# A second feed-forward over tokens sorted by expert, in place of all experts over all tokens

**Profile.** How to read it: one execution, slowest core, us unless ns; L and a number is a source line. 1 busy time by engine, 2 the same in 40 slices (tenths; PEclk the granted TensorE clock), 3 DMA queues, 4 the chain that set the end, 5 groups by cost and what they waited for, 6 DMA issues and landing times.

```text
span 1083.5 us, 17979 instructions
## 1 busy us (share of the span) xinstructions
PE 961.3 (89%) x6128; PEld 464.6 (43%) x6135; DVE 749.5 (69%) x1554; ACT 562.8 (52%) x621; POOL 354.1 (33%) x744
## 2 busy tenths in 40 slices
PE   5799999999999875799857889999999889999996
PEld 3222223223223543599724333333333335666664
DVE  7689999999997687244445977777778225654456
ACT  4479889888987322122216035455655665322232
POOL 2164345345335300478815013333333431000000
PEclk9599999999999998899955689999999989999999
DMA  5201101100200412267535221122201300001001
GB/s 199 98 2 44 45 1 44 44 24 19 83 1 2 137 29 54 61 160 189 97 88 199 94 90 46 50 86 90 73 17 44 104 2 1 1 15 44 1 1 40
DMA packets 49837, 65.45 MB, mean 60 GB/s; under 512 B 7800, under 2 KB 37848, under 8 KB 46296
## 3 DMA queue, kind: packets, MB, share of 16 engines
q1 hardware_dynamic: 43280, 58.63, 17.4%
q0 software_dynamic: 5632, 4.46, 2.9%
q10 hardware_dynamic: 864, 1.57, 0.4%
HBM read 51.74 MB, written 12.91 MB: 60 GB/s over the span
## 4 chain that ended last, share of the span: by engine, by line
PE 62%; DVE 23%; issue 7%; ACT 4%; DMA 2%; POOL 1%; DVEq 0%; SPq 0%; ACTq 0%
PE causal_ps L1243 10%; PE acc_ps L769 9%; DVE mx L518 6%; PE acc_ps L1111 6%; PE tail_ps L1057 5%; PE tail_ps L1258 5%; DVE R L1609 4%; PE causal_ps L1094 4%; PE causal_ps L967 3%; DVE tails L1615 3%; PE causal_ps L731 3%; PE tail_ps L967 2%; PE acc_ps L977 2%; PE causal_ps L742 2%; ACT EX L1476 2%
## 5 line engine op out<-in xcount | busy, mean ns | idle before, releaser
L1476 ACT ACTIVATE EX<-causal_ps 128x1024 f32<-128x1024 f32 (+1 forms) x160 | 147.0, 938 | 146.7 <-PE causal_ps L1094 145.5
L518 DVE TENSOR_REDUCE mx<-tail_ps 128x1 f32<-128x512 f32 x266 | 157.4, 633 | 39.2 <-PE tail_ps L1060 21.4
L1335 ACT ACTIVATE R<-R 128x2048 f32<-128x2048 f32 (+1 forms) x80 | 134.7, 1737 | 0.5 <-DVE R L1609 0.5
L1243 PE MATMUL causal_ps<-XT,w 128*128 128x512 f32 x256 | 115.7, 594 | 1.0 <-DVE hid_f L2033 1.0
L1094 PE MATMUL causal_ps<-QE,KE 75*128 75x512 bf16 (+3 forms) x384 | 102.6, 338 | 10.9 <-ACT EX L1476 5.5
L1057 PE MATMUL tail_ps<-KM,QM 72*128 72x512 bf16 (+1 forms) x320 | 102.2, 346 | 8.8 <-DVE mx L518 3.0
L1609 DVE TENSOR_SCALAR R<-causal_ps 128x1024 f32<-128x1024 f32 (+1 forms) x88 | 93.9, 1069 | 14.8 <-PE causal_ps L731 13.7
L1342 ACT ACTIVATE R<-R 128x1792 f32<-128x1792 f32 (+4 forms) x80 | 100.5, 1268 | 0.0
L1615 DVE TENSOR_REDUCE tails<-causal_ps 128x1 f32<-128x768 f32 (+4 forms) x96 | 92.8, 967 | 10.6 <-PE causal_ps L742 9.9
L1517 ACT ACTIVATE act_f<-causal_ps 128x512 f32<-128x512 f32 x64 | 38.1, 597 | 119.2 <-PE causal_ps L1243 119.2
L2262 POOL TENSOR_TENSOR pacer<-eps_ln 128x1 f32<-128x1 f32 x160 | 31.3, 196 | 210.0 <-ACT EX L1476 209.3
(11 more groups left out here) (306 smaller groups left out, 1618.9 us busy)
## 6 DMA issues: line engine op xcount, KB each, us to landing
QS<-q_parts SPq DMA_DIRECT2D x8, 576.0 KB
KS<-k_parts SPq DMA_DIRECT2D x24, 192.0 KB
QM<-q_parts SPq DMA_DIRECT2D x8, 576.0 KB
KM<-k_parts SPq DMA_DIRECT2D x24, 192.0 KB
QE<-q_parts SPq DMA_DIRECT2D x8, 576.0 KB
KE<-k_parts SPq DMA_DIRECT2D x24, 192.0 KB
wg<-in_wg_t SPq DMA_DIRECT2D x16, 256.0 KB
wu<-in_wu_t SPq DMA_DIRECT2D x16, 256.0 KB
```

The source lines that it names most:

```text
L518: return reduce(mx[:, par, hh, o0:o0 + step * (cnt - 1) + 1:step], scores[:, 0:cnt * w].rearrange("p (c w) -> p c w", w=w), AX.X, op, **how)
L1243: mm = pe.matmul(banks[2 * m + o], w[:, k, m * P:(m + 1) * P], XT[:, n * BANK:(n + 1) * BANK], start=True, stop=True)
L1335: act.activation(R4[:, rp, h0:h0 + 2, 0:width], R1[:, rp, h0:h0 + 2, 0:width], ACT.Square).then_inc(squared, 1)
L1476: act.activation(EX[:, rp, hh, 0:width], causal_ps[hh % 2][:, 0:width], ACT.Exp, scale=float(D) ** -0.5).then_inc(exp_done, 1)
```

**Timings so far.**

- three timed runs: 1080.46 us median (1079.54 to 1086.42)
- span of the profiled execution: 1083.5 us
- PE busy: 961.3 us (89%)
- DVE busy: 749.5 us (69%)
- ACT busy: 562.8 us (52%)
- POOL busy: 354.1 us (33%)
- PE busy, 897 to 950 us / 950 to 1070 us: 52.32 of 53 us / 119.68 of 120 us
- POOL busy, 897 to 950 us / 950 to 1070 us: 2.49 us / 0
- DMA packets: 49,837, 65.45 MB, mean 60 GB/s, best slice 199 GB/s

**Computes.**

```python
def _L1_ffn_ref(hidden_states, Wg, W1, W3, W2):
    B, S, D, F, E, K = (4, 256, 128, 256, 8, 2)
    x = hidden_states.reshape(-1, d)                     # 2048 x 128
    gates = jax.nn.softmax(x @ Wg, axis=-1)              # 2048 x 8
    top_g, top_i = jax.lax.top_k(gates, K)
    top_g = top_g / top_g.sum(axis=-1, keepdims=True)
    w = jnp.zeros((t, e), x.dtype).at[jnp.arange(t)[:, None], top_i].add(top_g)
    gate_h = jax.nn.silu(jnp.einsum('td,edf->etf', x, W1))
    up = jnp.einsum('td,edf->etf', x, W3)
    y = jnp.einsum('etf,efd->etd', gate_h * up, W2)
    out = jnp.einsum('te,etd->td', w, y)
    return out.reshape(b, s, d)
...
x = _layernorm(x + _L1_ffn_ref(x, ...), axis=-1)
```

**Modification.** For each half, ones and zeros of the chosen experts (`sel`) are counted by small products with triangular matrices; each expert's count is rounded up to a multiple of 128, and every (token, choice) gets a slot. GpSimd writes each token's row (its 128 values, 8 weights and 8 destinations) to its two slots in a DRAM table of 23 tiles, `sorted_rows`. The table is filled with zeros and with destinations for unused slots during the attention. It is read back; each tile of 128 rows is transposed and goes through the expert that its number, read into a TensorE register, selects from weights that all lie in SBUF. The weighted result goes by an indirect scatter to `y_rows`, one row for each choice, and two plain loads and additions give the sum. The first pairs no longer run between the steps of half 1.

```diff
-FFN = ([(e, n) for half in range(2) for e in range(HALF_E) for n in (2 * half, 2 * half + 1)]
-       + ...
+LT = (TOP * T + E1 * (P - 1)) // P
+NL = B * LT
...
 # sync: filling the table, in the second attention
+            for b in range(B):
+                rows = sorted_rows[b].rearrange("(j p) w -> p j w", p=P)
+                sp.dma_start(rows[:, :, 0:P + E1], pad_zero[:, :].unsqueeze(1).broadcast_to([P, LT, P + E1])
+                             ).then_inc(zeros_out, 16)
+                sp.dma_start(rows[:, :, P + E1:XR], pad_to[:, b * LT:(b + 1) * LT, :]).then_inc(zeros_out, 16)
...
+            for b in range(B):
+                sp.wait_ge(f_sent[b], 16 * KT * TOP)
+                sp.dma_start(SR[:, b, :, :], sorted_rows[b].rearrange("(j p) w -> p j w", p=P)).then_inc(weights[b], 16)
+            for b in range(B):
+                sp.wait_ge(scattered[b], 16 * (NH * E0 // 2 + LT))
+                for n in range(b * CH // B, (b + 1) * CH // B):
+                    for c, z in enumerate((Z, Z_two)):
+                        first = c * B * T + n * BANK
+                        sp.dma_start(z[:, n * CT:(n + 1) * CT, :], y_rows[first:first + BANK, :]...
...
 # tensor
-            def ffn_up(p, m):
-                e, n = FFN[p]
-                ...
-                for w, o in ((w1, 0), (w3, 1)):
-                    mm = pe.matmul(banks[2 * m + o], w[:, k, m * P:(m + 1) * P],
-                                   XT[:, n * BANK:(n + 1) * BANK], start=True, stop=True)
+            def up(q):
+                b, j = divmod(q, LT)
+                i, k = divmod(j, CT)
+                pe.wait_ge(xt_sb, 3 * CH + NG * b + i + 1)
+                at_least(pe, f_hid, q - 1)
+                e = pe.value_load(expert_i[0:1, q:q + 1], min_val=0, max_val=E1 - 1)
+                pe.matmul(banks[q % 2], ST[:, (NG * b + i) % 2, k * P:(k + 1) * P],
+                          w13[:, bass.ds(e, 1), :].rearrange("p o f -> p (o f)"), start=True, stop=True).then_inc(f_up, 1)
+                return e
+            def turn_hidden(q):
+                pe.wait_ge(f_hid, q + 1)
+                at_least(pe, f_ht, q - 1)
+                for m in range(F1 // P):
+                    mm = pe.transpose(banks[2 + q % 2][:, m * P:(m + 1) * P], hid_f[:, q % 2, m * P:(m + 1) * P], ident[:, :])
+                mm.then_inc(f_hid_turned, 1)
+            def down(q, e):
+                pe.wait_ge(f_ht, q + 1)
+                at_least(pe, f_out, q)
+                for m in range(F1 // P):
+                    mm = pe.matmul(banks[4][:, 0:P], hid_t[:, q % 2, m * P:(m + 1) * P],
+                                   w2[:, bass.ds(e, 1), m, :].rearrange("p o d -> p (o d)"), ...)
                 mm.then_inc(f_y, 1)
 
-            ffn_up(0, 0)
             run_all(exp_sums(NQ - 1, 1, NS - 1))
-            ...
+            total_experts(0, 5, 4)
+            turn_exp(NQ - 1, causal_ps[0])
+            place(0, 5, 4)
             turn_y(1, 2, 7)
             turn_y(1, 3, 6)
...
             route_half(1, 7)
-            for p in range(6, len(FFN)):
-                down(p - 2)
-                up(p)
+            count_half(1, 6, 7)
+            total_experts(1, 6, 7)
+            place(1, 6, 7)
+            expert_of = {}
+            for q in range(NL + 2):
+                if q < NL:
+                    ...   # turn_sorted ahead of its tiles
+                    expert_of[q] = up(q)
+                if 0 < q <= NL:
+                    turn_hidden(q - 1)
+                if q > 1:
+                    down(q - 2, expert_of.pop(q - 2))
...
 # scalar, one tile
+                act.activation(act_f[:, q % 2, :], banks[q % 2][:, 0:F1], ACT.Silu).then_inc(f_act, 1)
+                act.activation(hid_t[:, q % 2, :], banks[2 + q % 2][:, 0:F1], ACT.Copy).then_inc(f_ht, 1)
 # vector, one tile
+                dve.tensor_tensor(hid_f[:, q % 2, :], act_f[:, q % 2, :], banks[q % 2][:, F1:2 * F1], ALU.mult
+                                  ).then_inc(f_hid, 1)
+                dve.tensor_scalar(y_out[:, q, :], banks[4][:, 0:P], w_slot[:, q // LT, 0, q % LT:q % LT + 1], None, ALU.mult).then_inc(f_out, 1)
...
 # gpsimd, after hide_later(NQ - 1, ...)
+            pool.wait_ge(zeros_out, 16 * (1 + 2 * B))
+            for b in range(B):
+                pool.wait_ge(f_slots, b + 1)
+                for t in range(KT):
+                    for c in range(TOP):
+                        pool.indirect_dma_start(out=sorted_rows[b], in_=X[:, b * KT + t, :], in_offset=None,
+                                                out_offset=bass.IndirectOffsetOnAxis(
+                                                    ap=to_slot[:, b, c * KT + t:c * KT + t + 1].bitcast(U32), axis=0)).then_inc(f_sent[b], 16)
+            for q in range(NL):
+                pool.wait_ge(f_out, q + 1)
+                pool.indirect_dma_start(out=y_rows, in_=y_out[:, q, :], in_offset=None,
+                                        out_offset=bass.IndirectOffsetOnAxis(ap=to_row[:, q:q + 1].bitcast(U32), axis=0)
+                                        ).then_inc(scattered[q // LT], 16)
```

**Forecast.** Half 0's scatters and reload bring the first tile to 948 us; TensorE's 46 tiles add 104 us, to 1052 us, nearly tied with GpSimd at 1048 us; an 18 us end makes 1070 us, range 1045 to 1103 us.

**After the run.** Change in run time: -3.6%.

The kernel after takes 1043.18 us (median of 4 runs, 1039.68 to 1046.28) against 1080.66 us before: a ratio of 0.9643, with a 95% interval of 0.9612 to 0.9675. That is 37.5 us or 3.6% shorter. The prediction said 1070 us, with 1045 us as its lowest.

What follows compares the result with a forecast made beforehand.

Steps and rivals of the forecast that it cites:

- a sorting scatter: GpSimd's indirect scatters into the sorted table: one follows another every 1.86 us, 1.59 of them busy.
- landing and reload: Between half 0's last scatter and first tile: 3.9 us median landing, then 1.7 MB loaded at 199 GB/s; 933 to 948 us.
- a register load: Each tile loads its expert number into a TensorE register: estimated 0.5 us, with no row pricing it.
- Slots of half 0 known: Before the sorting scatters: half 0's slots are known about 903 us.
- 16 scatters of half 0 done: GpSimd, after half 0's slots: its rows are sent by 933 us.
- Their landing, reload, first tile: After half 0's scatters: landing and loading 1.7 MB back bring the first tile to about 948 us.
- 46 tiles: TensorE, after the first tile starts: 2.25 us for a tile, 104 us in all, ending at 1052 us.
- From the last result to the end: After the tiles: last scatter's landing, reload, two additions, moments, scaling and store, estimated 18 us; old tail about 8 us.
- GpSimd nearly ties with TensorE: At the tiles' end: GpSimd, with 46 output scatters behind its 32, free at 1048 us; TensorE's tiles end at 1052 us.
- The products of a tile: TensorE work for a tile: up product 0.86 us, two down products 0.44, three transposes 0.4; 1.75 us.
- The strongest case: In the tiles: register load with dynamic addresses at 1.1 us makes a tile 2.85 us, kernel ending near 1098 us.
- The padding writes: During the attention: some 12,000 small packets might delay its loads; no size in time given.

**Why the prediction was wrong, and what held.**

The change pays because the tiles cost TensorE half of what the dense pairs did. All experts over all tokens took 32 x 5.22 = 167 us of TensorE after 899 us; 46 sorted tiles take 90.2 us, from 932.4 to 1022.6 us, which is 77 us less. Some 8 us of other products after 899 us (half 1's last sums, projection, transposes and gating) stood between the old pairs and now run while the sorting is waited for. Against these 85 us stand 34 us from the last attention sums to the first tile (898.2 to 932.4) and 10 us at the end, which takes 17.9 us in place of about 8. That leaves 41 us; in the profiled executions the stretch from about 899 us to the end shrank from 184 to 142 us. The two timed medians differ by 37.5 us, because the profiled execution of the old kernel (span 1083.5 us) was slower than its median.

The prediction had this mechanism and its direction, and forecast 1070 us. What failed were three prices: a sorting scatter at 1.86 us (1.27 measured), landing and reload at 15 us (9.4), and a register load that TensorE was to pay in full at 0.5 us (0.19). Term by term, against the trace of the kernel after:

| Step | Predicted | Measured | Off by |
|---|---|---|---|
| Slots of half 0 known | 903 us | 902.7 us | 0 |
| 16 scatters of half 0 done | 933 us | 923.0 us | 10 |
| Their landing, reload, first tile | 15 us on, 948 us | 9.4 us on, 932.4 us | 6 more |
| 46 tiles | 104 us | 90.2 us | 14 |
| From the last result to the end | 18 us | 17.9 us | 0 |
| Sum | 1070 us | 1040.5 us | 30 |

**The price of a scatter was read from the wrong row.** The prediction took 1.86 us from one scatter to the next from the first mixture's scatters, which add into their table (1.59 us busy and 0.3 us between). The new ones write plainly: 0.97 us busy, 1.27 us apart. With the adding taken from the first mixture's scatters, and nothing else changed, these fell from 1.58 to 0.985 us and the kernel took 1037.2 us; with adding put into the second mixture's output scatters they rose from 0.97 to 1.56 us and the kernel to 1055.5 us, with GpSimd 10 us behind TensorE at the end. The old trace had the right price too: the plain gathers of the first mixture, beside those scatters, took 0.979 us:

```profile
L2211 POOL DMA_INDIRECT G<-xs_rows,idx x32: 940/979/1204, 439.6 to 523.2; - x32
```

The terms that hung on this were 10 us at the start, and the statement that GpSimd nearly ties with TensorE. It did not: its scatters waited 27.1 us in sum for results. That half 0's scatters are on the path at all was right: with 16 more of them ahead, 20.8 us of scatters, the first tile came 24 us later and the kernel took 1066.4 us.

**Landing and reload were mis-sized.** The prediction's own two terms, the median landing of an adding scatter (3.9 us) and 1.7 MB at 199 GB/s (8.5 us), make 12.4 us; it wrote 15 and gave no reason for the rest. Measured, the reload leaves 1.4 us after the last scatter's issue has ended (923.0 to 924.4), and its rows are in use 8.0 us later. So the transfer was about right, and the landing and the unexplained 2.6 us were too much. The landing is shorter in part because nothing is added: with the adding taken from the first mixture, its last scatter landed in 2.24 us in place of 3.27 (one trace each).

**The register load was charged in full to TensorE, and most of it overlaps.** It had no row, and 0.5 us stood for it. That is near the 0.6 us for which it holds the sequencer, but TensorE goes on with the products already queued. With constant experts in its place the tiles took 81.5 us in place of 90.2, and the kernel 1034.3 us: 0.19 us a tile, 8.7 us for all 46, not 23. A second load on top cost 0.36 us a tile (1060.1 us for the kernel). With the load moved behind the previous up product, 0.86 us of queued work in place of 0.45 (the two down products), the tiles took 81.8 us: it cost nothing. So its place sets its price. That the price is what the queue does not cover is the likely reason, but not a rule to the tenth of a us: with the same down products ahead, one up product starts 0.34 us late (the "issue" line at 985.85 us) and the next not at all (987.97 us). The Trainium skill, in "Runtime: NRT & Kernel Launch" under "Instruction fetch mechanics", gives about 200 ns a register for the register loads that the runtime puts around a kernel. The 302 ns of this trace, a load from SBUF inside the kernel, are of that order, not the same.

**The products of a tile came out right, in part by luck.** The prediction built 1.75 us; without loads a tile takes 81.5 / 46 = 1.77 us. But from the chain's rows a tile's own work is 0.86 up, 0.45 down and 0.33 for three transposes (two for 0.22, four for 0.44), 1.64 us. Of the other 6 us about 2.7 are the first tiles' transposes and first two up products, which ran at half the clock (1.10 and 3.78 us in the kernel after, where later ones take 0.44 and 1.72).

**The end came out right by its sum.** The prediction had the last scatter's landing and the reload on the path, 18 us in all. In the trace these 17.9 us hang on VectorE instead, which goes from half 0's additions straight to half 1's. With half 0's moved among half 1's tiles the chain did run over the last scatter's landing and the reload, and the end still took 17.0 us (1018.5 to 1035.5): the two ways nearly tie.

**What might have made it slower did not come.** The strongest case had 1.1 us for register load and dynamic addresses. Constant addresses saved only 0.19 us, load included, and with the load out of the way dynamic ones cost nothing (81.8 against 81.5 us of tiles). The padding writes, the other risk, cost nothing that the traces show: TensorE is busy 37.43 us of 640 to 680 us while the DMA engines' share is at 0.57, against 37.40 us at 0.23 before.

The low granted clock while TensorE waits, a mean of 0.60 from 897 to 932 us, cost nothing up to the first tile: with unused products in the waits it was 0.77 in place of 0.56 between the first scatter and the first tile, and that stretch took 29.8 in place of 29.7 us. What the first tile waits for is the scatters and the reload. Behind it the low clock did cost about 2 us, in the first two up products (3.78 us in place of 1.72), and the unused products did not take that away (3.58 us, 1045.5 us for the kernel).

Two misplacements were left in the kernel. With half 0's slots worked out before the last attention sums it took 1038.8 us, and with the loads moved behind the previous up product as well 1032.7 us, a ratio of 0.9539 (0.9493 to 0.9585) to the kernel before.

**What to carry to other kernels.**

Before a price is taken from a row for a new instruction, compare everything that it does, not only its name: adding or plain writing made 0.6 us of 1.6 here, and the plain price stood one row away. A price on a sequencer is not yet a price on its engine: where it must stand still for a moment (a register load), put the longest queued product in front of that moment. Sorting for experts pays when the products saved are well over what is exposed while nothing else can run. Here 85 us came off the path, 77 of them saved products, against 44 us of waiting and a longer end, and of the 44 a better order took 4.4 (the slots worked out earlier).

**What was not expected of the hardware.**

An adding indirect DMA of 128 rows held GpSimd for 1.56 to 1.59 us, a plain one for 0.97 to 0.99, whether gather or scatter and whether rows had 512 or 576 bytes.

TensorE's granted clock differed between executions in a stretch that no kernel here changed. In the attention of the second block, between 680 and 800 us, all but two traces show 1.00; that of the kernel with unused products, none of which has run by then, shows less (windows):

```profile
core 0: us, PE busy (x) PEld busy (x) DVE busy (x) ACT busy (x) POOL busy (x), PEclk, DMA share, GB/s
680.00:800.00 120.00, 111.76 (x752) 42.29 (x754) 84.83 (x160) 62.19 (x67) 39.53 (x174) 0.91 0.22 68
```

The kernel after, in the same stretch:

```profile
680.00:800.00 120.00, 110.94 (x814) 42.39 (x811) 90.75 (x169) 65.80 (x73) 41.41 (x184) 1.00 0.19 61
```

The first got through 752 matrix-product records in that time and reached its first scatter at 912.6 us, the other through 814 and at 902.7 us, 9.9 us earlier. The kernel with the loads moved ahead had the same 0.91 in its profiled execution and reached its first scatter at 913.9 us, so its trace ends at 1042.9 us although its tiles were 8.4 us shorter. It can go the other way: the last 24 passes of attention sums took 4.90 us in the kernel after (granted clock 0.71 from 887 to 905 us) and 2.54 us in the one with unused products, ahead of the first of these (0.97 from 897 to 915 us). Timed runs of one kernel spread by 2 to 12 us, so differences of a few us were read from stretches of a trace as well. What makes the clock differ there was not tried, and that it is the whole of the difference in time is not shown.
